# One clamp read from PSUM, and wide broadcast instructions in the text stage of a fused embedding kernel

## The chip, the cores and the metric

The kernel runs on one core of one Trainium2 chip. The metric is the device time of one execution in microseconds (us). A core has five engines that run side by side, each with its own queue of instructions, and they meet only through semaphores: TensorE (PE, matmuls into PSUM; PEld is its weight load), VectorE (DVE), ScalarE (ACT), GpSimd (POOL) and SyncE (SP, which issues DMAs).

## The reference

Four parts are computed, all in float32. Images: x is (64, 64 channels, 64, 64); for each 4 x 4 window a query made from the window's mean attends to its 16 pixels, with layer norm over the channels of both, giving 256 tokens of 64 channels per sample.

```python
q = _ln(reduce_feats, ln_q_w, ln_q_b) @ Wq.T
kv = _ln(unf, ln_kv_w, ln_kv_b) @ Wkv.T
attn = softmax(einsum('bhpd,bhpnd->bhpn', q * scale, k), axis=-1)
aggre = einsum('bhpn,bhpnd->bhpd', attn, v)
```

Text: 128 byte ids per sample, each under 64, go as one-hot vectors through three small convolutions (7, 5 and 3 taps), which gate an embedding. Each id has a wave packet with a center and four widths, evaluated at 128 positions:

```python
xd = continuous_positions[:, None, :] - center[..., None]
z = xd / width[..., None]                      # for each of 4 scales
basis = exp(-0.5 * z * z) * cos(phase[..., None] + TWO_PI * z)
semantic_field = einsum('bsp,bsd->bpd', basis_total, amps)
```

The two are joined to (64, 384, 64), then a linear attention with 16 heads (mixing) and a feed-forward layer with 16 experts, of which each token uses 2, are added.

## The kernel before, in words

The program is a sequence of blocks with a barrier of all engines between them: `constants`, `text`, `windows`, `mixing` and `experts`. In each, every engine has its own `body(i, ...)`, which `run` unrolls as a software pipeline; the order of work on an engine is the order written in its body, with explicit semaphore waits.

`text` takes 16 steps of four samples. In a step VectorE's order is: the z block, which for each sample b and scale k computes (pos - center) * inv_w as one tensor_scalar of 128x128 with two scalars per partition (L567 to L570; partitions are the 128 ids, columns the 128 positions; the trace puts it at L568); a clamp of z to +-30 over all 2048 columns (L573); the packet of the step before, four instructions (L579); the one-hot of the step after, two instructions of 64 partitions each, one per half and with an offset of one column between the halves (L586 to L588); `raised` (L593) and `frac` (L597); the small parameter instructions center, shift, width, inv_w (L603 to L612); gates, factor and amps (L617 to L624). ScalarE's order is bell (Exp), wave (Sin), two Gelus, z_sq (Square of the clamped z), the copy of the field, and small instructions; each change of function loads a table. TensorE does the embedding lookup, the convolutions and the field. GpSimd only clears three tiles at the start. SP issues, per step, ids (256 KB, every row of 2 KB to all 128 partitions, after the one-hot that read the last ones), pos (256 KB, after the z block) and a fill of the `pages` buffer (1320 KB); after its last step it issues the first image loads.

`windows` takes 32 pairs of samples, which the prediction calls rounds. VectorE's order in a round g is: four qk products (L956, each frees a k projection in PSUM); weighted(0), weighted(1), gather(0) of the pair before; score (L966), its maximum over the window, the subtraction of it (L970); gather(1); total and its reciprocal; weighted(2), gather(2), weighted(3), gather(3); and, for the next pair, the variance p_stat - mean_sq (L990) and its clamp at zero (L992). The variance shares its SBUF tile with `score`. In L992 the zero is a column of constants called `none`, broadcast over 512 columns, so the instruction has two SBUF inputs. ScalarE then takes logarithm and exponential of it (L921, L926), after the widening copies L870. TensorE's order around this is: k projections 2 and 3 (each waits for a qk product that frees its PSUM buffer), the output projection, v projections 0 and 1, the score matmuls into p_stat (L795), v projection 2, spreads (L755, which broadcast the softmax weights), the sums of squares into p_stat (L762), the query's parts, k projection 0, the matmul L840 that follows GpSimd's q_norm (L1044) and whose result ScalarE copies to qs (L914), spread, k projection 1, spread. GpSimd's order is two adds over the image (L1013, 128x1024, each followed by L1017), two smaller ones, the token, the softmax weight (L1032, L1035), w_lo and q_norm. SP loads one pair of 2 MB per round.

Of the kernel before, what the change touches and what calls it, by code (L numbers as in the profile page):

```python
# [25 lines left out]
I32 = mybir.dt.int32  # L26
U32 = mybir.dt.uint32
ACT = mybir.ActivationFunctionType
ALU = mybir.AluOpType
# [3 lines left out]
C = 64  # L33
P = 128
# [4 lines left out]
TXT_T = 128  # L39
# [33 lines left out]
def zero(nc, sems):  # L73

    with nc.Block() as block:  # L75
        @block.gpsimd
        def _(pool):
            for sem in sems:
# [4 lines left out]


F32_PARTS = [("ident", 128), ("center", 128), ("average", 128), ("mean32", 64), ("head32", 64),
             ("center4", 64), ("mask4", 128), ("byte_pos", 1), ("none", 1), ("eps", 1), ("tiny", 1),
             ("pad_place", 1), ("earlier", 36), ("row_no", 6), ("vocab", 1), ("row_of_ones", 128)]
F16_PARTS = [("ident16", 128), ("ones16", 128), ("before16", 128), ("duo_no", DUOS), ("spread16", 2 * 128)]

# [252 lines left out]
def text(nc, n):  # L342
# [4 lines left out]
    with ExitStack() as ctx:  # L347
# [3 lines left out]
        def bank(name):  # L351
# [5 lines left out]
        PAD_ROWS = PAGES * P // STEPS  # L357
        PAD1, PAD2, PAD3 = TXT_T + 6, TXT_T + 4, TXT_T + 2
        UNSCALE = 1.0 / W_SCALE
        ids = sb("ids", [P, FOUR, TXT_T], I32)  # L360
        pos = sb("pos", [P, 2, FOUR, TXT_T])

        onehot = sb("onehot", [P, FOUR, PAD1], FP16)
# [27 lines left out]
        p_c1, p_c2, p_ctx, p_field = (bank(x) for x in ("p_c1", "p_c2", "p_ctx", "p_field"))  # L391
        p_emb = [bank("p_emb0"), bank("p_emb1")]
        names = ("parts_hi parts_mid parts_done ids_in onehot_done c1_ready gelu1_done c2_ready gelu2_done ctx_ready emb_ready "
                 "gates_done loc_done gates_eased factor_done amps_done width_made width_eased shift_made params_done z_done "
                 "clamped squared bell_done rounded frac_done wave_done packet_done field_ready field_copied zeroed")
        s = {name: ctx.enter_context(nc.semaphore("t_" + name)) for name in names.split()}
        pos_in = [ctx.enter_context(nc.semaphore(f"t_pos_in{k}")) for k in range(2)]
        W = lambda name: n.w[:, W_AT[name][0]:W_AT[name][1]]
# [15 lines left out]
        with nc.Block() as block:  # L414
            @block.sync
            def _(sp):
                def body(i, u, pre, new, old, fin, out):
                    if not new:
                        return
                    wait(sp, s["onehot_done"], 2 * i)  # L420
                    sp.dma_start(ids[:, :, :].rearrange("p b t -> p (b t)"),
                                 n.in_ids[0, bass.ds(i * 512, 512)].partition_broadcast(P)).then_inc(s["ids_in"], 16)
                    wait(sp, s["z_done"], i - 1)
                    sp.dma_start(pos[:, u % 2, :, :].rearrange("p b t -> p (b t)"),
                                 n.in_pos[0, bass.ds(i * 512, 512)].partition_broadcast(P)).then_inc(pos_in[u % 2], 16)
                    sp.dma_start(n.pages[bass.ds(i * PAD_ROWS, PAD_ROWS), :].rearrange("(k p) w -> p k w", p=P),
                                 n.pad[:, :].unsqueeze(1).broadcast_to([P, PAD_ROWS // P, ROW])).then_inc(n.pages_padded, 16)

                sp.wait_ge(n.pad_made, 1)
                run(sp, body)  # L430

                for u in range(3):
                    load_pair(sp, n, u, 0)

            @block.tensor
            def _(pe):
                mm = nc.tensor.matmul

                def body(i, u, pre, new, old, fin, out):
                    if new:  # L440


                        wait(pe, s["amps_done"], i - 1)
                        wait(pe, s["loc_done"], i - 1)
                        for b in range(FOUR):
                            for part in range(3):
                                last = mm(p_emb[u % 2][:, 68 * b:68 * b + 68], onehot[:, b, 3:3 + TXT_T], emb[:, part, :],
                                          start=(part == 0), stop=(part == 2))
                        last.then_inc(s["emb_ready"], 1)
                    if old:  # L450
                        pe.wait_ge(s["gelu2_done"], i)
                        wait(pe, s["gates_done"], i - 1)
                        for q in range(2):
                            for tap in range(3):
                                last = mm(p_ctx[:, 2 * q:2 * q + 2], hidden2[:, q, tap:tap + TXT_T],
                                          n.w[:, W_AT["c3"][0] + 2 * tap:W_AT["c3"][0] + 2 * tap + 2], start=(tap == 0), stop=(tap == 2))
                        last.then_inc(s["ctx_ready"], 1)
                    if new:
                        pe.wait_ge(s["gelu1_done"], i + 1)
                        wait(pe, s["gelu2_done"], i)  # L460
                        for k in range(2):
                            for tap in range(5):
                                last = mm(p_c2[C * k:C * k + C, 0:2 * TXT_T], n.w[:, W_AT["c2"][0] + C * tap:W_AT["c2"][0] + C * tap + C],
                                          hidden1[:, k:4:2, tap:tap + TXT_T], start=(tap == 0), stop=(tap == 4), tile_position=(0, C * k))
                        last.then_inc(s["c2_ready"], 1)
                    if pre:
                        pe.wait_ge(s["onehot_done"], 2 * i + 4)
                        wait(pe, s["gelu1_done"], i + 1)
                        if isinstance(i, int) and i < 0:
                            pe.wait_ge(s["parts_done"], 3)  # L470
                            pe.wait_ge(s["zeroed"], 3)
                        for j in range(4):
                            for part in range(2):
                                last = mm(p_c1[:, :], c1[:, part, j, :], onehot[:, :, 2 * j:2 * j + TXT_T],
                                          start=(j + part == 0), stop=(j == 3 and part == 1))
                        last.then_inc(s["c1_ready"], 1)
                    if fin:
                        pe.wait_ge(s["packet_done"], 4 * (i - 1))
                        pe.wait_ge(s["amps_done"], i - 1)
                        wait(pe, s["field_copied"], i - 2)  # L480
                        for b in range(FOUR):
                            for k in range(SC):
                                last = mm(p_field[C * (b % 2):C * (b % 2) + C, P * (b // 2):P * (b // 2) + P], amps[:, (u - 2) % 4, b, :],
                                          packet[:, k, b, :], start=(k == 0), stop=(k == SC - 1), tile_position=(0, C * (b % 2)))
                        last.then_inc(s["field_ready"], 1)

                run(pe, body)
# [52 lines left out]
            def _(dve):  # L540
# [17 lines left out]
                def body(i, u, pre, new, old, fin, out):  # L558
                    if old:
# [3 lines left out]
                        wait(dve, s["squared"], i - 1)  # L563
                        wait(dve, s["frac_done"], i - 1)
                        dve.wait_ge(s["params_done"], i)
                        for b in range(FOUR):
                            for k in range(SC):  # L567
                                last = V.tensor_scalar(z[:, k, b, :], pos[:, v, b, :], center[:, v, b:b + 1], inv_w[:, v, b, k:k + 1],  # L568
                                                       ALU.subtract, ALU.mult)
                        last.then_inc(s["z_done"], 1)  # L570
                        dve.wait_ge(s["z_done"], i)

                        V.tensor_scalar(z[:, :, :, :], z[:, :, :, :], 30.0, -30.0, ALU.min, ALU.max).then_inc(s["clamped"], 1)  # L573
# [5 lines left out]
                            V.scalar_tensor_tensor(packet[:, k, :, :], bell[:, k, :, :], sw2[:, k:k + 1], wave[:, k, :, :],  # L579
                                                   ALU.mult, ALU.mult).then_inc(s["packet_done"], 1)  # L580
                    if pre:
                        dve.wait_ge(s["ids_in"], 16 * (i + 2))
                        wait(dve, s["emb_ready"], i + 1)
                        if isinstance(i, int) and i < 0:
                            dve.wait_ge(s["zeroed"], 1)
                        for half in range(2):  # L586
                            V.tensor_scalar(onehot[C * half:C * half + C, :, 3 - half:3 - half + TXT_T], ids[C * half:C * half + C, :, :],
                                            K("vocab")[C * half:C * half + C, :], None, ALU.is_equal).then_inc(s["onehot_done"], 1)  # L588
                    if old:
                        dve.wait_ge(s["clamped"], i)  # L590
                        v = (u + 1) % 2
# [36 lines left out]
            @block.gpsimd  # L628
            def _(pool):
                G = nc.gpsimd  # L630
                G.memset(onehot[:, :, :], 0.0).then_inc(s["zeroed"], 1)
                G.memset(hidden1[:, :, :], 0.0).then_inc(s["zeroed"], 1)
                G.memset(hidden2[:, :, :], 0.0).then_inc(s["zeroed"], 1)

# [9 lines left out]
def windows(nc, n):  # L644
# [3 lines left out]
    with ExitStack() as ctx:  # L648
# [71 lines left out]
        with nc.Block() as block:  # L720
# [10 lines left out]
            def _(pe):  # L731
                mm = nc.tensor.matmul

                def body(g, u, i, cur, nxt, prev, out):
# [54 lines left out]
                    if cur:  # L789

                        pe.wait_ge(s["qk_done"], 4 * g + 4)
                        pe.wait_ge(s["var_done"], g + 1)
                        for smp in range(2):
                            for p in range(NP):
                                last = mm(p_stat[32 * p:32 * p + 32, :], head32[:, 32 * smp:32 * smp + 32], qk[:, p, smp, :],  # L795
# [135 lines left out]
            def _(dve):  # L931
                V = nc.vector

                def body(g, u, i, cur, nxt, prev, out):
# [51 lines left out]
                    if nxt:  # L986
                        dve.wait_ge(s["mean_sq_done"], g + 2)
                        dve.wait_ge(s["sq_ready"], 2 * g + 4)
                        wait(dve, s["rstd_done"], g + 1)
                        V.tensor_tensor(var[:, :], p_stat[:, :], mean_sq[:, :], ALU.subtract).then_inc(s["var_done"], 1)  # L990
                        dve.wait_ge(s["var_done"], g + 2)
                        V.tensor_tensor(var[:, :], var[:, :], K("none").broadcast_to([P, CHUNK]), ALU.max).then_inc(s["var_clamped"], 1)  # L992

                run(dve, body)

# [859 lines left out]
```

## Time and profile before

| | us |
|---|---|
| median of 3 runs | 1947.13 |
| lowest, highest | 1942.85, 1948.53 |
| the profiled execution | 1944.73 |
| its span, first to last instruction | 1942.9 |

| engine | busy us | share of the span |
|---|---|---|
| PE | 1618.3 | 83% |
| PEld | 960.4 | 49% |
| DVE | 1510.0 | 78% |
| ACT | 1118.4 | 58% |
| POOL | 1089.0 | 56% |

The execution's own time holds 1.8 us around the span. The shares are means over stages with different limits, so a stage has to be read by itself. Two sides of a stage are of use: how full each engine is, and, in one step in order of time, which instruction waits and for whom. Matmuls overlap, so TensorE's busy time is not its peak rate.

### The profile page before, as it was taken

The page shows a single profiled execution, that of the slowest core. Times are in us where ns is not written, and L with a number is a line of the kernel's source. Part 1 is how long each engine was busy: PE and PEld are TensorE (multiplying, and loading weights), DVE is VectorE, ACT ScalarE, POOL GpSimd, SP SyncE. Part 2 cuts the span into 40 slices and gives each one's busy share as a digit, 9 for nine tenths or more (in the row PEclk, how much of TensorE's full clock was granted, in tenths as well). Part 3 has the DMA queues.
Part 4 walks back from the last instruction along what each step waited for, and adds up shares of the span by engine and source line. Part 5 has one row for each costly group of instructions (what it writes and reads, how often), then busy time and mean ns, then how long its engine had stood idle before and what let it go on. Part 6 is the DMA issues. An engine that isn't in the chain of part 4 may idle for free. (4 is left out here: it accounts for less than half of the span.)

```text
span 1942.9 us, 42283 instructions
## 1 busy us (share of the span) xinstructions
PE 1618.3 (83%) x12394; PEld 960.4 (49%) x12395; DVE 1510.0 (78%) x4269; ACT 1118.4 (58%) x1861; POOL 1089.0 (56%) x1260
## 2 busy tenths in 40 slices
PE   4788758998999999989678888888853899999997
PEld 2555532222222222222146666666643788888886
DVE  4999947999999999999737888878752666666664
ACT  1888855566666666666467767667621444444443
POOL 0000017677667667677213777767764677777776
PEclk9888869999999999999889999999966999999999
DMA  6566621232232232231020000000002222222221
GB/s 165 126 139 132 175 110 45 87 128 91 86 130 86 86 130 86 91 125 44 1 44 6 31 31 31 32 30 31 30 33 48 63 65 62 68 69 70 70 58 29
DMA packets 117628, 144.03 MB, mean 74 GB/s; under 512 B 16462, under 2 KB 103361, under 8 KB 113296
## 3 DMA queue, kind: packets, MB, share of 16 engines
q1 hardware_dynamic: 101136, 123.40, 22.3%
q0 software_dynamic: 16384, 19.37, 3.1%
q8 instruction: 46, 0.75, 0.2%
q14 instruction: 62, 0.51, 0.1%
HBM read 101.76 MB, written 45.09 MB: 76 GB/s over the span
## 5 line engine op out<-in xcount | busy, mean ns | idle before, releaser
L1794 POOL DMA_INDIRECT out_h<-y,x_rows x320 | 314.6, 983 | 139.6 <-issue 94.0
L1013 POOL TENSOR_TENSOR tree<-xs 128x1024 f32<-128x1024 f32 x64 | 151.4, 2365 | 255.7 <-POOLq L75 253.2
L1540 POOL DMA_INDIRECT pages<-rows,place_i x192 | 199.2, 1037 | 75.2 <-issue 74.0
L1739 ACT ACTIVATE act<-p_h 128x512 f32<-128x512 f32 x160 | 95.5, 597 | 248.8 <-PE p_h L1697 248.8
L870 ACT ACTIVATE w_wide<-p_w 128x1024 f32<-128x1024 f32 x128 | 131.2, 1025 | 180.2 <-PE p_w L755 179.1
L1771 DVE SCALAR_TENSOR_TENSOR hid<-p_h,x_rows,act 128x128 f32<-128x128 f32 x640 | 180.2, 344 | 37.1 <-ACT act L1739 30.6
L1721 PE MATMUL p_y<-w,hid_t 128*128 x1280 | 176.9, 279 | 21.4 <-issue 19.1
L1697 PE MATMUL p_h<-w,xt 128*128 x1280 | 169.3, 273 | 11.8 <-DVE hid L1771 8.8
L1721 PEld LDWEIGHTS p_y<-w,hid_t 128*128 128x128 f32 x1280 | 155.2, 190 | 39.8 <-issue 39.8
L744 PE MATMUL p_kv<-xs,wk 64*64 64x512 f32 x1024 | 141.8, 626 | 35.6 <-DVE qk L956 34.4
L941 DVE TENSOR_TENSOR w_wide<-p_kv,w_wide 128x1024 f32<-128x1024 f32 x128 | 152.9, 1215 | 18.8 <-PE p_kv L744 17.6
L956 DVE TENSOR_TENSOR qk<-p_kv,qs 128x1024 f32<-128x1024 f32 x128 | 150.6, 1215 | 10.3 <-PE p_kv L744 8.2
L947 DVE TENSOR_REDUCE agg<-w_wide 128x64 f32<-128x1024 f32 x128 | 155.6, 1216 | 2.2
L1697 PEld LDWEIGHTS p_h<-w,xt 128*128 128x128 f16 x1280 | 123.9, 97 | 34.1 <-issue 16.1
L744 PE MATMUL p_kv<-xs,wv 64*64 64x512 f32 x1024 | 135.1, 618 | 0.7 <-DVE qk L956 0.6
L1765 DVE COPY xt<-p_x 128x256 f16<-128x256 f16 x160 | 46.6, 291 | 109.0 <-PE p_x L1704 108.8
L874 ACT ACTIVATE squares<-xs 128x2048 f32<-128x2048 f32 x64 | 126.3, 1973 | 0.0
L1032 POOL TENSOR_TENSOR weight<-ex,rstd 128x512 f32<-128x512 f32 x32 | 41.0, 1280 | 132.0 <-ACT ex L889 132.0
L1710 PE MATMUL p_ht<-f,hid 128*128 128x128 f32 x640 | 98.1, 276 | 0.5 <-DVE hid L1771 0.5
L1743 ACT ACTIVATE hid_t<-p_ht 128x512 f32<-128x512 f32 x160 | 95.5, 597 | 3.6 <-PE p_ht L1710 1.4
L1017 POOL TENSOR_TENSOR tree<-tree 128x512 f32<-128x512 f32 x64 | 91.3, 1426 | 5.0
L744 PEld LDWEIGHTS p_kv<-xs,wk 64*64 64x64 f32 x1024 | 29.1, 133 | 118.6 <-issue 118.5
(289 smaller groups left out, 3929.7 us busy)
## 6 DMA issues: line engine op xcount, KB each, us to landing
xs<-in_x SPq DMA_DIRECT2D x32, 2048.0 KB, 7.7
pages<-pad SPq DMA_DIRECT2D x16, 1320.0 KB, 9.6
x_rows<-pages SPq DMA_DIRECT2D x160, 132.0 KB, 2.2
out_h<-y,x_rows POOLq DMA_INDIRECT x320, 2.2
ids<-in_ids SPq DMA_DIRECT2D x16, 256.0 KB, 5.6
pos<-in_pos SPq DMA_DIRECT2D x16, 256.0 KB, 3.5
pages<-rows,place_i POOLq DMA_INDIRECT x192, 2.4
raw<-in_w SPq DMA_DIRECT2D x4, 512.0 KB, 8.2
```

The source lines that it names most:

```text
L744: last = mm(p_out[C * par:C * par + C, CHUNK * smp:CHUNK * smp + CHUNK], matrix[rows, rows], window_order(xs[rows, slot, chunk(p, par)]), ...
L870: A(w_wide[:, 2 * both:2 * both + 2, smp, :], p_w[:, :].rearrange("p (k x) -> p k x", k=2), ACT.Copy).then_inc(s["wide_copied"], 1)
L874: A(squares[:, :], xs[:, un, HALF * par:HALF * par + HALF], ACT.Square).then_inc(s["squared"], 1)
L941: V.tensor_tensor(w_p, p_kv[p % 2][:, :], w_p, ALU.mult).then_inc(s["wv_done"], 1)
L947: V.tensor_reduce(agg[:, :, WC * p:WC * p + WC], w_wide[:, p, :, :].rearrange("p s (w k) -> p s w k", k=WIN), X, ALU.add).then_inc(s["redu ...
L956: V.tensor_tensor(qk[:, p, :, :].rearrange("p s (w k) -> p s w k", k=WIN), p_kv[p % 2][:, :].rearrange("p (s w k) -> p s w k", s=2, k=WIN) ...
L1013: G.tensor_tensor(tree1[:, :].rearrange("p (y rowx) -> p y rowx", rowx=128), halves[:, rows, 0, :], halves[:, rows, 1, :], ALU.add).then_i ...
L1540: G.indirect_dma_start(out=n.pages, out_offset=bass.IndirectOffsetOnAxis(ap=place_i[:, (u - 8) % 4, r:r + 1], axis=0), in_=rows[:, (u - 8) ...
L1697: last = mm(p_h[v][:, 2 * P * je:2 * P * je + 2 * P], xt[:, v, je // 2, :], n.w12[:, bass.ds(e, 1), part, :, :].rearrange("p o w h -> p (o ...
L1721: last = mm(p_y[:, P * (je // 2):P * (je // 2) + P], hid_t[:, v, je, :], n.w[:, bass.ds(e * C + W_AT["w3"][0], C)].unsqueeze(1).broadcast_ ...
L1771: last = V.scalar_tensor_tensor(hid[:, v, je, :], by_expert(p_h[v])[:, je, 1, :], rows[:, u, je // 2, at:at + 1].bitcast(FP32), act1[:, v, ...
L1794: nc.gpsimd.indirect_dma_start(out=out_rows, out_offset=bass.IndirectOffsetOnAxis(ap=rows[:, uo, j, ROW_NO:ROW_NO + 1], axis=0), in_=y[:, ...
```

## The change

In the windows stage the variance is written back to p_stat in PSUM, and the clamp reads it from there with an immediate 0.0 and writes the SBUF tile. The column `none` goes. TensorE's score matmuls, which overwrite p_stat, wait for the clamp instead of the subtraction.

In the text stage the 16 instructions of the z block become two: `away` = pos - center for all four samples, and z = away * inv_w for all scales, with broadcasts. A wait stands between them. pos is reloaded after `away` and not after z. The ids tile gets a column more per sample; its lower and upper partitions are loaded by two DMAs of 64 partitions with the offset of one column, and the spare column holds -1, which matches no id, so that one instruction makes the whole one-hot. Two small memsets on GpSimd write the -1 ahead of the others.

```diff
-        ids = sb("ids", [P, FOUR, TXT_T], I32)
+        IDS_W = TXT_T + 1
+        ids = sb("ids", [P, FOUR, IDS_W], I32)
+        away = sb("away", [P, FOUR, TXT_T])
...
-                    wait(sp, s["onehot_done"], 2 * i)
-                    sp.dma_start(ids[:, :, :].rearrange("p b t -> p (b t)"),
-                                 n.in_ids[0, bass.ds(i * 512, 512)].partition_broadcast(P)).then_inc(s["ids_in"], 16)
-                    wait(sp, s["z_done"], i - 1)
+                    wait(sp, s["onehot_done"], i)
+                    for half in range(2):
+                        sp.dma_start(ids[C * half:C * half + C, :, 1 - half:1 - half + TXT_T],
+                                     n.in_ids[0, bass.ds(i * 512, 512)].partition_broadcast(C).rearrange("p (b t) -> p b t", b=FOUR)).then_inc(s["ids_in"], 16)
+                    wait(sp, s["away_done"], i - 1)
...
-                        for b in range(FOUR):
-                            for k in range(SC):
-                                last = V.tensor_scalar(z[:, k, b, :], pos[:, v, b, :], center[:, v, b:b + 1], inv_w[:, v, b, k:k + 1],
-                                                       ALU.subtract, ALU.mult)
-                        last.then_inc(s["z_done"], 1)
+                        V.tensor_tensor(away[:, :, :], pos[:, v, :, :], center[:, v, :].unsqueeze(2).broadcast_to([P, FOUR, TXT_T]),
+                                        ALU.subtract).then_inc(s["away_done"], 1)
+                        dve.wait_ge(s["away_done"], i)
+                        V.tensor_tensor(z[:, :, :, :], away[:, :, :].unsqueeze(1).broadcast_to([P, SC, FOUR, TXT_T]),
+                                        inv_w[:, v, :, :].rearrange("p b k -> p k b").unsqueeze(3).broadcast_to([P, SC, FOUR, TXT_T]),
+                                        ALU.mult).then_inc(s["z_done"], 1)
...
-                        for half in range(2):
-                            V.tensor_scalar(onehot[C * half:C * half + C, :, 3 - half:3 - half + TXT_T], ids[C * half:C * half + C, :, :],
-                                            K("vocab")[C * half:C * half + C, :], None, ALU.is_equal).then_inc(s["onehot_done"], 1)
+                        V.tensor_scalar(onehot[:, :, 2:2 + IDS_W], ids[:, :, :], K("vocab"), None, ALU.is_equal).then_inc(s["onehot_done"], 1)
...
+                for half in range(2):
+                    G.memset(ids[C * half:C * half + C, :, TXT_T * half:TXT_T * half + 1], -1).then_inc(s["ids_edged"], 1)
+                pool.wait_ge(s["ids_edged"], 2)
...
-                        pe.wait_ge(s["var_done"], g + 1)
+                        pe.wait_ge(s["var_clamped"], g + 1)
...
-                        V.tensor_tensor(var[:, :], p_stat[:, :], mean_sq[:, :], ALU.subtract).then_inc(s["var_done"], 1)
+                        V.tensor_tensor(p_stat[:, :], p_stat[:, :], mean_sq[:, :], ALU.subtract).then_inc(s["var_done"], 1)
                         dve.wait_ge(s["var_done"], g + 2)
-                        V.tensor_tensor(var[:, :], var[:, :], K("none").broadcast_to([P, CHUNK]), ALU.max).then_inc(s["var_clamped"], 1)
+                        V.tensor_scalar(var[:, :], p_stat[:, :], 0.0, None, ALU.max).then_inc(s["var_clamped"], 1)
```

The mixing stage has the same text in both kernels.

## Rows read from the trace of the kernel before

**Rows 1.** Busy time by stretch (us), then granted clock, DMA share, GB/s; text, then windows.

```profile
50.00:100.00 50.00, 40.10 (x276) 27.95 (x274) 49.22 (x129) 41.72 (x56) 0.00 (x0) 0.81 0.58 127
500.00:600.00 100.00, 91.65 (x726) 23.53 (x724) 96.04 (x94) 64.11 (x88) 68.13 (x54) 1.00 0.26 93
```

**Rows 2.** Groups of instructions by line: busy us, mean ns, idle before; VectorE, text stage.

```profile
L568 DVE TENSOR_SCALAR z<-pos,wave_center,inv_w 128x128 f32<-128x128 f32 x256 | 66.9, 339 | 0.5 <-issue 0.3
L597 DVE SCALAR_TENSOR_TENSOR frac<-raised,z 128x2048 f32<-128x2048 f32 x16 | 36.7, 2293 | 0.6
L573 DVE TENSOR_SCALAR z<-z 128x2048 f32<-128x2048 f32 x16 | 19.6, 1227 | 0.5
L587 DVE TENSOR_SCALAR onehot<-ids,f 64x512 f16<-64x512 int32 x32 | 15.4, 480 | 9.5 <-DMA ids<-in_ids 9.0
```

**Rows 3.** One text step in order of time: start us, us, engine, line, [idle before].

```profile
165.23 4.18 DVE L568 TENSOR_SCALAR z<-pos,wave_center,inv_w 128x128 f32<-128x128 f32 x16
169.44 1.23 DVE L573 TENSOR_SCALAR z<-z 128x2048 f32<-128x2048 f32 x1
170.70 1.91 ACT L520 ACTIVATE z_sq<-z 128x2048 f32<-128x2048 f32 x1 [1.90 <-DVE z L573]
173.23 0.99 DVE L587 TENSOR_SCALAR onehot<-ids,f 64x512 f16<-64x512 int32 x2
174.26 1.68 DVE L593 TENSOR_SCALAR raised<-z,shift 128x512 f32<-128x512 f32 x4
175.97 2.29 DVE L597 SCALAR_TENSOR_TENSOR frac<-raised,z 128x2048 f32<-128x2048 f32 x1
176.48 1.28 ACT L503 ACT_TABLE_LOAD   x1
179.65 2.64 DVE L568 TENSOR_SCALAR z<-pos,wave_center,inv_w 128x128 f32<-128x128 f32 x10
```

**Rows 4.** Single lines: duration ns min/median/max, first and last start us, forms.

```profile
L992 DVE TENSOR_TENSOR score<-score,f x32: 691/2366/2786, 293.5 to 932.5; 128x512 f32<-128x512 f32 x32
L970 DVE TENSOR_TENSOR score<-score,top x32: 691/692/695, 305.8 to 943.6; 128x512 f32<-128x512 f32 x32
L990 DVE TENSOR_TENSOR score<-p_stat,mean_sq x32: 671/680/692, 292.7 to 931.8; 128x512 f32<-128x512 f32 x32
```

**Rows 5.** One round of the windows stage in order of time.

```profile
600.36 0.68 DVE L990 TENSOR_TENSOR score<-p_stat,mean_sq 128x512 f32<-128x512 f32 x1
600.54 2.35 POOL L1013 TENSOR_TENSOR tree<-xs 128x1024 f32<-128x1024 f32 x1
601.07 2.37 DVE L992 TENSOR_TENSOR score<-score,f 128x512 f32<-128x512 f32 x1
...
604.72 2.22 PE L744 MATMUL p_kv<-xs,wk 64*64 64x512 f32 x16 [1.12 <-DVE qk L956]
...
621.63 2.37 DVE L992 TENSOR_TENSOR score<-score,f 128x512 f32<-128x512 f32 x1
...
622.01 0.47 ACT L914 ACTIVATE qs<-p_q,bq 128x256 f32<-128x256 f32 x1 [1.68 <-PE p_q L840]
...
625.27 2.22 PE L744 MATMUL p_kv<-xs,wk 64*64 64x512 f32 x16 [1.12 <-DVE qk L956]
```

**Rows 6.** The last round with a clamp, in order of time.

```profile
915.44 2.22 PE L744 MATMUL p_kv<-xs,wk 64*64 64x512 f32 x16 [1.12 <-DVE qk L956]
...
932.50 0.69 DVE L992 TENSOR_TENSOR score<-score,f 128x512 f32<-128x512 f32 x1
...
933.42 2.35 DVE L956 TENSOR_TENSOR qk<-p_kv,qs 128x1024 f32<-128x1024 f32 x2 [0.23 <-ACT qs L914]
...
935.07 1.95 PE L744 MATMUL p_kv<-xs,wk 64*64 64x512 f32 x16
```

**Rows 7.** The tile ids: who waited (us, times), and time to landing.

```profile
  DMA ids<-in_ids: 9.0, 3
DMA to landing us min/median/max: 3.9/5.6/8.2
```

More of the change, by code:

```diff
@@ L85 @@
 F32_PARTS = [("ident", 128), ("center", 128), ("average", 128), ("mean32", 64), ("head32", 64),
-             ("center4", 64), ("mask4", 128), ("byte_pos", 1), ("none", 1), ("eps", 1), ("tiny", 1),
+             ("center4", 64), ("mask4", 128), ("byte_pos", 1), ("eps", 1), ("tiny", 1),
              ("pad_place", 1), ("earlier", 36), ("row_no", 6), ("vocab", 1), ("row_of_ones", 128)]
@@ L393, in text @@
         names = ("parts_hi parts_mid parts_done ids_in onehot_done c1_ready gelu1_done c2_ready gelu2_done ctx_ready emb_ready "
-                 "gates_done loc_done gates_eased factor_done amps_done width_made width_eased shift_made params_done z_done "
-                 "clamped squared bell_done rounded frac_done wave_done packet_done field_ready field_copied zeroed")
+                 "gates_done loc_done gates_eased factor_done amps_done width_made width_eased shift_made params_done away_done z_done "
+                 "clamped squared bell_done rounded frac_done wave_done packet_done field_ready field_copied zeroed ids_edged")
         s = {name: ctx.enter_context(nc.semaphore("t_" + name)) for name in names.split()}
@@ L466, in body @@
                     if pre:
-                        pe.wait_ge(s["onehot_done"], 2 * i + 4)
+                        pe.wait_ge(s["onehot_done"], i + 2)
                         wait(pe, s["gelu1_done"], i + 1)
@@ L581, in body @@
                     if pre:
-                        dve.wait_ge(s["ids_in"], 16 * (i + 2))
+                        dve.wait_ge(s["ids_in"], 32 * (i + 2))
                         wait(dve, s["emb_ready"], i + 1)
                         if isinstance(i, int) and i < 0:
+                            dve.wait_ge(s["ids_edged"], 2)
                             dve.wait_ge(s["zeroed"], 1)
-                        for half in range(2):
-                            V.tensor_scalar(onehot[C * half:C * half + C, :, 3 - half:3 - half + TXT_T], ids[C * half:C * half + C, :, :],
-                                            K("vocab")[C * half:C * half + C, :], None, ALU.is_equal).then_inc(s["onehot_done"], 1)
+                        V.tensor_scalar(onehot[:, :, 2:2 + IDS_W], ids[:, :, :], K("vocab"), None, ALU.is_equal).then_inc(s["onehot_done"], 1)
                     if old:
```

## The prediction

> **What bounds the kernel now.** I read the table by stretches first. In the text stage VectorE is busy 49.2 of 50 us, ScalarE 41.7 and TensorE 40.1 [rows 1]; in the windows stage VectorE is busy 96.0 of 100 us, TensorE 91.7, ScalarE 64.1 and GpSimd 68.1 [rows 1]. Both stages that the diff touches have VectorE full, the second with TensorE close behind. Nothing in mixing or experts is edited, so I leave their time alone. Then I read one step of each stage in order of time, since a share does not say what is late next.
>
> The text step from one z block to the next lasts 179.65 - 165.23 = 14.42 us [rows 3], and VectorE has no named wait in it. ScalarE waits 1.90 us for the clamped z, and for frac from 177.76, when its table load ends, to 178.26 [rows 3]: 2.4 us of room.
>
> The windows stage repeats 31 times between the 32 clamps (first at 293.5, last at 932.5 us [rows 4]), 639.0 / 31 = 20.61 us each. The row to see is the clamp, L992. It writes 128x512 floats like L970, which takes 691 to 695 ns; but the clamp goes from 691 to 2786 ns with a median of 2366 [rows 4]. In the trace it starts at 601.07, 0.53 us after GpSimd's 2.35 us add began, and ends at 603.44; GpSimd's add ends at 602.89 [rows 5]. It stands still until GpSimd is through and then runs for some 0.55 us. One clamp of the 32 has no GpSimd add after q_norm: the last, at 932.50, and it took 0.69 us [rows 6]. So 31 clamps pay 2.37 - 0.69 = 1.68 us each for GpSimd's company. The instruction before it, L990, reads p_stat in PSUM and one SBUF tensor, and takes 671 to 692 ns in all 32 cases [rows 4], though GpSimd's add began under it (at 600.54, with L990 running from 600.36 to 601.04 [rows 5]).
>
> **The change, windows stage.** The subtraction writes p_stat instead of score: same shape, 0.68 us. The clamp becomes one input from PSUM and a constant. Nearest row: L990, 0.68 us with GpSimd running. Bounds: 0.48 us (L587, a tensor_scalar of 512 columns, 480 ns [rows 2]) and 2.37 us, if it stays blocked. I take 0.68, since the source is PSUM as in L990. VectorE then reaches qk 2.37 - 0.68 = 1.69 us earlier. TensorE's score matmuls now wait for the clamp instead of the subtraction of the round before; that is one instruction later in the chain that ends before the first of the four qk, and the matmuls wait for the fourth qk: cost 0.
>
> The Trainium skill, page "SBUF — State Buffer", section "SBUF: two separate sides", says that VectorE and GpSimd share a port pair as an exclusive lock, taken by a VectorE instruction with two SBUF inputs or in a two-port mode. The old clamp has two SBUF inputs, and its 2366 ns agree; by this rule the new one takes no lock, and the sum is the one below.
>
> What is late next? The wait of qk at the end of the chain. I follow the TensorE projection that waits for qk: it starts at 604.72 and again at 625.27 [rows 5], 20.55 us later, and the second time it waited 1.12 us for qk. So it was free at 624.15. qk itself can't start before ScalarE's qs, 622.01 + 0.47 = 622.48, plus some 0.06; a qk product takes 2.35 / 2 = 1.18 us [rows 6], so the first is done at 623.72. The VectorE way gives 621.63 + 0.68 = 622.31, which is no longer last. So TensorE goes on at 624.15 and the round is 624.15 - 604.72 = 19.43 us, 1.12 less than 20.55. The last round, which has the short clamp already, bears this out: 935.07 - 915.44 = 19.63 us [rows 6], 0.92 less than 20.55; there VectorE waited 0.23 us for qs and TensorE not at all for qk. Two ways to one gain, 1.12 and 0.92; measured from the mean round of 20.61 they are 1.18 and 0.98. I take 1.08, the middle of these: 31 x 1.08 = 33.5 us. Ends: 0 if the clamp stays blocked, 31 x 1.69 = 52 us if nothing else were late.
>
> **The change, text stage.** Removed are 16 tensor_scalar of 128x128, each 339 ns [rows 2] but overlapped: from the first to the start of the next instruction 169.44 - 165.23 = 4.21 us [rows 3]. Added are a 128x512 tensor_tensor with a broadcast (L970 has this form: 0.69 us [rows 4]) and a 128x2048 one with two SBUF inputs (L597 is one: 2.293 us [rows 2]), and a wait between them, which costs 0.03 us as between L990 and L992 (601.04 to 601.07 [rows 5]), as does the next. Sum 0.69 + 2.29 + 0.06 = 3.04 us, a gain of 1.17. No row has the wide one's two broadcasts. Bounds: 1.23 us (L573, 2048 elements from one input [rows 2]) and 4.59 us, twice L597, if each element took twice as long. I take 2.29, since L970's broadcast costs no more per column than a plain input. GpSimd has no work in this stage [rows 1], so nothing can block the two.
>
> Against this part speaks the Trainium skill's "VectorE: DVE Perf Modes", section "Mode 2×_2P — use both read ports for one tensor": fp32 tensor_scalar in SBUF may run at two elements per cycle, tensor_tensor at one. The rows agree (2048 elements: 1.227 us in L573, 2.293 in L597 [rows 2]), but 16 short ones cost 4.21 us. The same rule makes the clamp from PSUM 0.68 and not 0.48; that 0.2 us would be lost to qs.
>
> The two onehot instructions take 174.26 - 173.23 = 1.03 us [rows 3]; one of 128x516 integers is 0.52 (480 ns [rows 2] and the gap), gain 0.51. Bounds of the gain: 0.31 if its odd inner length of 129 makes it as slow as L970 (0.69), and 0.55 without a gap.
>
> The step becomes 14.42 - 1.17 - 0.51 = 12.74 us on VectorE. ScalarE: z_sq starts 1.17 earlier, at 169.53, and its third table load ends at 177.76 - 1.17 = 176.59; frac ends at 178.26 - 1.68 = 176.58 [rows 3]. They meet, so ScalarE, with 12.0 us of its own work, is not yet the bound. TensorE's 40.1 of 50 us [rows 1] is 11.6 us per step, under 12.74. Gain: 16 z blocks x 1.17 = 18.7, 13 onehots in full flow x 0.51 = 6.6, together 25.3 us.
>
> The ids DMA becomes two on SP, of 128 KB each, in runs of 512 bytes for 2 KB ones. Now it lands 3.9 to 8.2 us after issue [rows 7]; in the flow it is issued when the onehots are done (174.26 [rows 3]) and needed a step later, so 12.7 - 8.2 leaves 4 us of cover. Without cover, in the first three steps VectorE waits 9.0 us for ids in all [rows 7]. The second issue delays pos and the pages transfer behind it on SP by one issue; both are read a step or more later. pos and pages go out earlier, after away instead of z. Lateness of the first three transfers: between -1 and +4 us; I take +0.3. GpSimd's two small memsets stand ahead of its first memset, while VectorE splits the weights before the first onehot: cost 0, and some 0.2 us if that cover were gone. Text total: 25 us. Its ends: 18.7 - 16 x 2.30 + 6.6 = -11.5 us with the wide multiply at 4.59 us, and 42 with it at 1.23; the second is out, as no tensor_tensor here has two elements per column time.
>
> **Sum.** The profiled execution took 1944.7 us (span 1942.9); 1944.7 - 33.5 - 25 = 1886.2, so **1886 us**. The median before is 1947.1, three runs between 1942.9 and 1948.5, so this execution was typical, 0.1% low. About 0.3% (6 us) is what a measurement of this kernel can tell from no change.
>
> **Rivals.**
>
> - A, only VectorE counts in the windows: 52 + 25 = 77, 1868 us. For it: 96% busy. Against: qs at 622.48 and the last round. Chance 0.08.
> - B, the text gain goes: ScalarE or the late ids takes the end of the step, or the wide multiply costs 3.4 us, halfway between 2.29 and 4.59, and the gain is some 6 us and not 25. For it: ScalarE and VectorE meet within 0.01 us in my sum. 1944.7 - 33.5 - 6 = 1905 us. Chance 0.13.
> - C, the change doesn't do what it says in the windows: a clamp reading PSUM still stands still behind GpSimd, or the write into PSUM is slow (1 us more would eat the gain). 1944.7 - 25 = 1920 us. Against: L990 in all its 32 cases. Chance 0.07.
> - D, the gain in both places is gone, within 6 us of before: chance 0.03.
> - E, slower. The windows round is near TensorE-bound, so a lower granted clock decides. TensorE is busy 91.7 of 100 us at a granted 1.00 [rows 1], thus 18.8 us per round; in the text stage, 80% busy, it was granted 0.81 [rows 1], a mix of the 2.4 and 1.2 GHz levels. If the windows fell to 0.85, near the text stage's, the round would be 19.43 + 18.8 x (1/0.85 - 1) = 22.7 us, 2.1 more than now, and 1944.7 + 31 x 2.1 - 25 = 1985. It decides from 21.4 us on, a clock of 0.905. Against it: the stretch with fewer gaps has the higher clock, and the change takes gaps out. Chance 0.04.
>
> The forecast has 0.65, with its own range of 1874 to 1898 (windows gain 28 to 40, text 20 to 28).
>
> **How the numbers follow.** The 80% range takes the forecast, A and most of B: 1866 to 1909. Faster by over 0.3%: 0.65 + 0.08 + 0.13 + 0.07 = 0.93; within: 0.03; slower: 0.04.
>
> **What would show it.** Right: the clamp at 0.66 to 0.70 us in all 32, qk waiting for ScalarE's qs some 0.2 us, TensorE's 1.12 us wait for qk gone, a round of 19.4 to 19.6 us; the z pair at 3.0 us, text step 12.7 to 12.9, ScalarE's wait before z_sq down to 0.7 us. Wrong: a clamp over 1 us, VectorE waiting for ids in the flow, a wide multiply over 2.5 us, a granted clock under 0.95 in the windows, or a changed time of mixing and experts.

## The result, and the profile after

| | us |
|---|---|
| before, median of 4 (lowest, highest) | 1945.61 (1942.85, 1948.53) |
| after, median of 4 (lowest, highest) | 1879.41 (1878.29, 1880.31) |
| after / before, 95% interval | 0.9663 (0.9647 to 0.9679) |
| the profiled execution of after, its span | 1880.31, 1878.5 |

The kernel is 66 us faster. The forecast was 1886 us, 7 us too high, and inside the range of 1866 to 1909. Between the two profiled spans lie 64.4 us. The barriers on SP give the stages. This is the view of one source line at a time for the kernel after; behind the three durations stand the start of the first and the last instruction.

```profile
L416 SPq EVENT_SEMAPHORE  x1: 17/17/17, 248.6 to 248.6; - x1
...
L75 SPq EVENT_SEMAPHORE  x2: 17/17/17, 251.1 to 907.4; - x2
...
L726 SPq EVENT_SEMAPHORE  x1: 17/17/17, 903.8 to 903.8; - x1
```

And the same of the kernel before:

```profile
L414 SPq EVENT_SEMAPHORE  x1: 17/17/17, 274.1 to 274.1; - x1
...
L75 SPq EVENT_SEMAPHORE  x2: 17/17/17, 276.7 to 973.0; - x2
...
L720 SPq EVENT_SEMAPHORE  x1: 17/17/17, 969.4 to 969.4; - x1
```

Windows went from 969.4 - 276.7 = 692.7 us to 903.8 - 251.1 = 652.7, a gain of 40.0. Text, counted from the barrier after the constants (22.0 and 21.8 us), went from 252.1 to 226.8, a gain of 25.3. Mixing (518.5 and 518.9) and experts (451.4 and 452.2) stayed where they were, each within 1 us. The prediction had 33.5 and 25.

The stretches, in the columns of [rows 1]; the first is text, the second windows:

```profile
50.00:100.00 50.00, 43.74 (x304) 29.92 (x304) 49.24 (x85) 46.69 (x63) 0.00 (x0) 0.84 0.67 155
500.00:600.00 100.00, 96.81 (x768) 25.00 (x764) 93.59 (x99) 68.39 (x94) 72.25 (x57) 1.00 0.28 105
```

In the windows TensorE went from 91.7 to 96.8 of 100 us and VectorE from 96.0 to 93.6: the bound changed engines. The granted clock stayed at 1.00, the upper of the two levels. In text VectorE stays full with 85 instructions in place of 129, ScalarE went from 41.7 to 46.7 of 50 us, and the clock is 0.84 where it was 0.81.

The edited lines of the windows stage, in the form of [rows 4]:

```profile
L998 DVE TENSOR_SCALAR score<-p_stat x32: 691/691/692, 267.3 to 866.4; 128x512 f32<-128x512 f32 x32
L996 DVE TENSOR_TENSOR p_stat<-p_stat,mean_sq x32: 687/690/705, 266.6 to 865.7; 128x512 f32<-128x512 f32 x32
```

The clamp takes 691 to 692 ns in all 32 cases, where the median was 2366 [rows 4]. The subtraction takes 0.01 us more now that it writes PSUM. Between the clamps lie (866.4 - 267.3) / 31 = 19.33 us, before 20.61. One round in order of time, to be laid beside [rows 5]:

```profile
574.57 0.69 DVE L996 TENSOR_TENSOR p_stat<-p_stat,mean_sq 128x512 f32<-128x512 f32 x1
574.83 2.36 POOL L1019 TENSOR_TENSOR tree<-xs 128x1024 f32<-128x1024 f32 x1
...
575.30 0.69 DVE L998 TENSOR_SCALAR score<-p_stat 128x512 f32<-128x512 f32 x1
...
575.75 0.47 ACT L920 ACTIVATE qs<-p_q,bq 128x256 f32<-128x256 f32 x1 [1.68 <-PE p_q L846]
...
576.35 2.35 DVE L962 TENSOR_TENSOR qk<-p_kv,qs 128x1024 f32<-128x1024 f32 x2 [0.37 <-ACT qs L920]
...
577.93 2.02 PE L750 MATMUL p_kv<-xs,wk 64*64 64x512 f32 x16
...
594.75 0.69 DVE L998 TENSOR_SCALAR score<-p_stat 128x512 f32<-128x512 f32 x1
```

GpSimd's add begins under the subtraction as before, but the clamp no longer stands still behind it. VectorE now waits for ScalarE's qs, and TensorE's projection at 577.93 waits for nothing, where it waited 1.12 us for qk [rows 5]. The next clamp comes 594.75 - 575.30 = 19.45 us later.

The text stage, VectorE's lines, in the form of [rows 4]:

```profile
L569 DVE TENSOR_TENSOR away<-pos,wave_center x16: 681/682/693, 35.8 to 227.2; 128x512 f32<-128x512 f32 x16
L572 DVE TENSOR_TENSOR z<-away,inv_w x16: 2291/2292/2293, 36.5 to 227.9; 128x2048 f32<-128x2048 f32 x16
L591 DVE TENSOR_SCALAR onehot<-ids,f x16: 481/484/493, 25.9 to 209.2; 128x516 f16<-128x516 int32 x16
```

One step in order of time, against [rows 3]:

```profile
139.23 0.68 DVE L569 TENSOR_TENSOR away<-pos,wave_center 128x512 f32<-128x512 f32 x1
...
139.95 2.29 DVE L572 TENSOR_TENSOR z<-away,inv_w 128x2048 f32<-128x2048 f32 x1
...
142.27 1.23 DVE L577 TENSOR_SCALAR z<-z 128x2048 f32<-128x2048 f32 x1
...
143.53 1.91 ACT L523 ACTIVATE z_sq<-z 128x2048 f32<-128x2048 f32 x1 [0.62 <-DVE z L577]
...
146.07 0.48 DVE L591 TENSOR_SCALAR onehot<-ids,f 128x516 f16<-128x516 int32 x1
...
146.46 1.67 DVE L596 TENSOR_SCALAR raised<-z,shift 128x512 f32<-128x512 f32 x4
148.17 2.29 DVE L600 SCALAR_TENSOR_TENSOR frac<-raised,z 128x2048 f32<-128x2048 f32 x1
149.31 1.28 ACT L506 ACT_TABLE_LOAD   x1
150.60 2.56 ACT L506 ACTIVATE wave<-frac,phase 128x512 f32<-128x512 f32 x4
151.85 0.68 DVE L569 TENSOR_TENSOR away<-pos,wave_center 128x512 f32<-128x512 f32 x1
```

The z block is 142.27 - 139.23 = 3.04 us where it was 4.21. From the start of onehot to the next instruction it is now 146.46 - 146.07 = 0.39 us where it was 1.03 [rows 3]. The step is 151.85 - 139.23 = 12.62 us where it was 14.42. ScalarE starts wave at 150.60, just as its table load ends (149.31 + 1.28); frac had ended at 150.46.

### The profile page after: what moved, and what is told of

It is laid out like the page before. It is cut to its first block and busy times, and to the rows that moved or that the text cites. A ratio compares the mean times of both kernels' runs of the same rounds, so it can differ in the third digit from the quotient of the medians.

```text
span 1878.5 us, 42065 instructions
## 1 busy us (share of the span) xinstructions
PE 1606.2 (86%) x12394; PEld 954.5 (51%) x12395; DVE 1433.4 (76%) x4029; ACT 1120.5 (60%) x1861; POOL 1078.0 (57%) x1262
## 5 line engine op out<-in xcount | busy, mean ns | idle before, releaser
L1019 POOL TENSOR_TENSOR tree<-xs 128x1024 f32<-128x1024 f32 x64 | 151.4, 2366 | 230.2 <-POOLq L75 227.6
L750 PE MATMUL p_kv<-xs,wv 64*64 64x512 f32 x1024 | 139.9, 623 | 0.9 <-DVE qk L962 0.6
L750 PE MATMUL p_kv<-xs,wk 64*64 64x512 f32 x1024 | 135.5, 612 | 1.1 <-DVE qk L962 0.9
L1023 POOL TENSOR_TENSOR tree<-tree 128x512 f32<-128x512 f32 x64 | 81.7, 1276 | 5.0
L768 PE MATMUL p_stat<-squares,f 128*32 128x512 f32 x512 | 69.6, 615 | 7.8 <-ACT squares L880 7.0
```

The source lines that it names most:

```text
L750: last = mm(p_out[C * par:C * par + C, CHUNK * smp:CHUNK * smp + CHUNK], matrix[rows, rows], window_order(xs[rows, slot, chunk(p, par)]), ...
L1019: G.tensor_tensor(tree1[:, :].rearrange("p (y rowx) -> p y rowx", rowx=128), halves[:, rows, 0, :], halves[:, rows, 1, :], ALU.add).then_i ...
```

## The experiments

Each of the eight ran with the kernel before on the same chip (medians 1944.09 us for the first four, 1943.68 for the last four, which ran on another chip). The two questions: do the two parts add up and what frees the clamp (the first four), and what is late next, in windows and in text (the other four).

**The windows part alone.** The kernel before with this and nothing else:

```diff
-pe.wait_ge(s["var_done"], g + 1)
+pe.wait_ge(s["var_clamped"], g + 1)
...
-V.tensor_tensor(var[:, :], p_stat[:, :], mean_sq[:, :], ALU.subtract).then_inc(s["var_done"], 1)
+V.tensor_tensor(p_stat[:, :], p_stat[:, :], mean_sq[:, :], ALU.subtract).then_inc(s["var_done"], 1)
...
-V.tensor_tensor(var[:, :], var[:, :], K("none").broadcast_to([P, CHUNK]), ALU.max).then_inc(s["var_clamped"], 1)
+V.tensor_scalar(var[:, :], p_stat[:, :], 0.0, None, ALU.max).then_inc(s["var_clamped"], 1)
```

> The kernel before with the windows part of the change alone (variance written to p_stat, clamp read from PSUM, TensorE waits for the clamp). Theory: the two parts are independent, and the windows stage has the 40.0 us that it had in the trace after (barrier to barrier 692.7 us before, 652.7 after); so 1945.6 - 40 = 1906 us, every clamp at 0.69 us, a round of 19.4 us. Rival: part of the 40 us came from the shifted start of the stage or of the image loads by the shorter text stage; then over 1912 us.

Measured: 1903.95 us (1902.47 to 1904.98), ratio 0.9793 (0.9758 to 0.9828). Windows took 652.8 us, as in the kernel after, and text 250.8.

**The text part alone.** The kernel after with the lines above put back (and the column `none`).

> The kernel after with the windows part undone (variance in SBUF, clamp as a tensor_tensor with the constant column). Theory: text stage barrier to barrier 226.8 us instead of 252.1, so 1945.6 - 25.3 = 1920 us, the clamp back at a median of 2.37 us. Rival as in the windows-only run: the sum of the two gains is not the whole; then outside 1916 to 1924 us.

Measured: 1919.06 us (1917.93 to 1923.08), ratio 0.9875 (0.9837 to 0.9912). Text took 228.0 us, windows 692.6, as before. The clamp is back at a median of 2377 ns. The two gains, 40.1 and 25.0 us of the medians, make 65 of the 66: the parts add up. Neither changes the other's stage by more than the stages scatter: in the four profiled executions with the text stage of before it took 250.8 to 252.1 us.

**A clamp from PSUM that keeps its two inputs.** Like the windows part alone, but with the constant's column as second input:

```diff
-V.tensor_scalar(var[:, :], p_stat[:, :], 0.0, None, ALU.max).then_inc(s["var_clamped"], 1)
+V.tensor_tensor(var[:, :], p_stat[:, :], K("none").broadcast_to([P, CHUNK]), ALU.max).then_inc(s["var_clamped"], 1)
```

> The kernel before with the variance written to p_stat, and the clamp still a tensor_tensor with the broadcast constant column as second input, read from p_stat. One input from PSUM, one from SBUF. Port theory (only two SBUF inputs make VectorE wait for GpSimd): 0.69 us in every round and the whole 40 us, 1906 us. Rival, the constant operand or the two-input form was the cost: the clamp stays over 2 us in most rounds and the time near 1945 us.

**A clamp from SBUF with an immediate.** The kernel before, with one line changed; source and target are in SBUF:

```diff
-V.tensor_tensor(var[:, :], var[:, :], K("none").broadcast_to([P, CHUNK]), ALU.max).then_inc(s["var_clamped"], 1)
+V.tensor_scalar(var[:, :], var[:, :], 0.0, None, ALU.max).then_inc(s["var_clamped"], 1)
```

> The kernel before with the clamp as a tensor_scalar with an immediate 0.0, the variance still in SBUF. Port theory with the rule that an instruction in a two-port mode takes the shared pair too (the Trainium skill, page SBUF - State Buffer, section SBUF: two separate sides): the clamp waits for GpSimd's add, which has some 1.85 us left when it comes, and then runs 0.3 to 0.5 us, so 2.1 to 2.4 us in most rounds, and the time 1938 to 1946 us. Rival, one SBUF input is enough to be free of GpSimd: 0.48 us in every round and 1906 us or a little less.

Measured for the first: 1904.16 us (1903.6 to 1905.04), ratio 0.9796 (0.9761 to 0.983), windows 651.8. For the second: 1933.92 (1932.22 to 1937.63), ratio 0.9949 (0.9933 to 0.9966), windows 682.9. The clamp of the two-input kernel, by its line:

```profile
L992 DVE TENSOR_TENSOR score<-p_stat,f x32: 691/692/692, 292.9 to 891.5; 128x512 f32<-128x512 f32 x32
```

The clamp of the immediate in SBUF:

```profile
L992 DVE TENSOR_SCALAR score<-score x32: 427/2109/2503, 292.1 to 921.7; 128x512 f32<-128x512 f32 x32
```

One clamp of that kernel in order of time:

```profile
656.11 0.68 DVE L990 TENSOR_TENSOR score<-p_stat,mean_sq 128x512 f32<-128x512 f32 x1
656.29 2.35 POOL L1013 TENSOR_TENSOR tree<-xs 128x1024 f32<-128x1024 f32 x1
...
656.83 2.09 DVE L992 TENSOR_SCALAR score<-score 128x512 f32<-128x512 f32 x1
...
658.72 1.33 POOL L1017 TENSOR_TENSOR tree<-tree 128x512 f32<-128x512 f32 x1
```

The two cases settle it. Two inputs cost nothing as long as one is in PSUM (692 ns); one input in SBUF stands still behind GpSimd like two (656.83 + 2.09 = 658.92, GpSimd's add ends at 658.64). So the move of the source to PSUM makes the gain, and the change of form adds nothing to it (1903.95 us against 1904.16). The immediate in SBUF takes 0.43 us only in two of its 32 cases, the second and the last. In the others it ends some 0.28 us after GpSimd's add, where the old clamp ended 0.55 us after it, and 30 x 0.27 = 8.1 us are most of the 9.8 that its windows gained. At 1933.92 us it is faster than the 1938 to 1946 expected. The Trainium skill, "SBUF — State Buffer", section "SBUF: two separate sides", says that VectorE and GpSimd share a port pair that one of them holds as a lock, and that a VectorE instruction takes it also in a two-port mode, not only with two SBUF inputs. The 2109 ns agree.

That the company is GpSimd's add shows in the kernel before where VectorE came first. Its second clamp took 0.69 us, and GpSimd's q_norm, which began under it, took 1.19 us where its median is 0.73:

```profile
311.83 0.69 DVE L992 TENSOR_TENSOR score<-score,f 128x512 f32<-128x512 f32 x1
311.91 1.19 POOL L1044 TENSOR_TENSOR q_norm<-q_cent,q_square 128x256 f32<-128x256 f32 x1
```

Not every VectorE instruction between two SBUF tiles is held up. The gather, a sum over the window, reads and writes SBUF too; at 599.22 us in the kernel before it ran beside GpSimd's w_lo (598.63 to 599.82), and none of its 128 cases is slow:

```profile
L947 DVE TENSOR_REDUCE agg<-w_wide x128: 1207/1216/1250, 322.0 to 965.4; 128x64 f32<-128x1024 f32 x128
```

**One more clamp.** The kernel after, with a clamp of p_stat in place ahead of the clamp, and the wait for it:

```diff
+V.tensor_scalar(p_stat[:, :], p_stat[:, :], 0.0, None, ALU.max).then_inc(s["var_more"], 1)
+dve.wait_ge(s["var_more"], 1 * (g + 1) + 1)
```

> The kernel after with one more clamp of p_stat in place per round on VectorE (same result, 0.72 us more VectorE work on the way to qk). TensorE theory: after the change VectorE waits 0.37 us for qs and the first qk is done some 0.35 us before TensorE comes to it, together 0.7 us of slack, so the round stays at 19.4 to 19.5 us and the time is 1879 to 1883 us. Rival, VectorE is still the bound (93 to 94 of 100 us busy): 31 x 0.72 = 22 us more, 1901 us.

**Two more clamps.** The same twice.

> The same with two more clamps (1.44 us). TensorE theory: 0.7 us of it is slack, the rest is paid, 31 x 0.72 = 22 us, 1902 us, and TensorE's wait for qk is back at some 0.7 us. Rival, VectorE is the bound: 1879 + 45 = 1924 us.

Measured: 1887.53 us (1885.36 to 1889.57), ratio 0.9706 (0.9687 to 0.9725), windows 660.5; and 1910.2 us (1908.49 to 1912.18), ratio 0.9822 (0.9804 to 0.984), windows 684.1. One more clamp is 0.72 us of VectorE's time per round (from 618.65 to 619.38 in its trace). The first cost 660.5 - 652.7 = 7.8 us, 0.25 per round; the second 23.6 us, 0.76 per round, its whole price. The waits, in us, times, longest; the kernel after from 362 to 862 us:

```profile
PE p_q L846 <- POOL q_norm L1050: 7.7, 25, 0.4
...
DVE qk L962 <- ACT qs L920: 10.2, 26, 0.5
```

One more clamp, from 400 to 850 us:

```profile
PE p_kv L750 <- DVE qk L962: 2.3, 13, 0.2
```

Two more clamps, the same stretch:

```profile
PE p_kv L750 <- DVE qk L962: 19.2, 22, 1.0
```

In the kernel after VectorE has 10.2 / 26 = 0.39 us of room per round, which is its wait for qs. The first added clamp uses that room up: the wait for qs is gone. TensorE's wait for qk is back in 13 of the 23 rounds, 2.3 / 13 = 0.18 us each. By what it cost the room is 0.72 - 0.25 = 0.47 us. The second has no room left. Both expectations were too low, since they gave the room as 0.7 us: 1887.5 lies between 1883 and the 1901 of a full VectorE, and 1910.2 between 1902 and 1924, each nearer to the first. So after the change VectorE alone doesn't set the round; by the waits TensorE and the chain through q_norm, p_q and qs do, and VectorE is 0.4 to 0.5 us behind. No run shortened that chain. After one more clamp the two engines are level, 95.6 and 95.8 of 100 us busy.

**The z block alone.** The kernel after with ids, its DMA and the one-hot as before:

```diff
-IDS_W = TXT_T + 1
+IDS_W = TXT_T
...
-V.tensor_scalar(onehot[:, :, 2:2 + IDS_W], ids[:, :, :], K("vocab"), None, ALU.is_equal).then_inc(s["onehot_done"], 1)
+for half in range(2):
+    V.tensor_scalar(onehot[C * half:C * half + C, :, 3 - half:3 - half + TXT_T], ids[C * half:C * half + C, :, :],
+                    K("vocab")[C * half:C * half + C, :], None, ALU.is_equal).then_inc(s["onehot_done"], 1)
```

> The kernel after with the one-hot as before: one ids DMA of 256 KB, two instructions of 64 partitions, no spare column. Theory: a step is 0.62 us longer (13 steps in flow, +8 us), but VectorE's waits for ids in the first three steps go from 13.0 back to 9.0 us (-4 us): 1879.4 + 4 = 1883 us, ids waits 9 to 10 us. Rival, the 4 us more of waiting come from reaching the waits earlier and not from the split DMA: then waits stay near 13 us and the time is 1887 us.

Measured: 1884.71 us (1883.42 to 1886.99), ratio 0.9692 (0.9674 to 0.971). Text took 234.4 us, so the one-hot part is worth 7.6 us in the kernel after. VectorE's waits for ids come to 10.1 us, near the 9 to 10 expected and not to the rival's 13:

```profile
  DMA ids<-in_ids: 10.1, 3
DMA to landing us min/median/max: 3.1/3.3/7.9
```

The third one-hot, which starts when its ids are there, before, with the z block alone, and after:

```profile
42.87 1.00 DVE L587 TENSOR_SCALAR onehot<-ids,f 64x512 f16<-64x512 int32 x2 [0.18 <-DMA ids<-in_ids]
...
42.57 1.00 DVE L590 TENSOR_SCALAR onehot<-ids,f 64x512 f16<-64x512 int32 x2 [1.44 <-DMA ids<-in_ids]
...
44.57 0.49 DVE L591 TENSOR_SCALAR onehot<-ids,f 128x516 f16<-128x516 int32 x1 [4.49 <-DMA ids<-in_ids]
```

So the split DMA brings the third ids 2.0 us later. The rest of the added waiting is VectorE reaching its waits earlier.

**Late fills.** The kernel after, but the first three fills of `pages` (1320 KB each) are not issued in the first three steps. SP issues them at the end of the text stage, behind the loads of the first images:

```diff
+                    if isinstance(i, int) and i < LATE:
+                        return
                     pad_pages(sp, i)
...
                 for u in range(3):
                     load_pair(sp, n, u, 0)
+                for i in range(LATE):
+                    pad_pages(sp, i)
```

> The kernel after with the first three fills of the pages buffer (1320 KB each) moved from the first three steps to behind the image loads at the end of the text stage. Theory: ids wait in the DMA queue behind these fills (issue at 34.95, there at 44.5 us), so without them they land 3 to 4 us after issue and 8 of the 13 us of waiting go: 1871 us. Rival 1: ids are late by their own transfer, then 1879 us. Rival 2: the image loads or the fills come late at the stage's end and give it back: 1875 us or more, with a longer gap before the first clamp.

Measured: 1872.24 us (1869.96 to 1875.74), ratio 0.9633 (0.9614 to 0.9651). The kernel after had 1879.41 us (1878.29 to 1880.31) and 0.9663 (0.9647 to 0.9679). Text took 220.3 us, 6.5 less, windows 652.1. The tile ids, who waited and the time to landing, first in the kernel after:

```profile
  DMA ids<-in_ids: 13.0, 3
DMA to landing us min/median/max: 3.1/3.6/9.0
```

With late fills:

```profile
  PE p_emb L459: 4.6, 2
  DMA ids<-in_ids: 0.3, 1
DMA to landing us min/median/max: 2.9/3.1/3.5
```

The 13.0 us of waiting for ids in the first steps are gone, and the longest landing falls from 9.0 to 3.5 us. Of these 12.7 us, 4.6 come back as a wait for TensorE's p_emb matmuls, which was hidden behind ids; of the other 8.1 the stage gained 6.5. The loads of ids were late because fills of 1320 KB were issued ahead of them. Whether they waited in SP's queue or shared the DMA engines with the fills, this run doesn't separate. This kernel is some 7 us faster than the kernel after: the two ranges of runs don't meet, though they were not timed side by side and the intervals of the two ratios overlap a little, so it rests on the stage's 6.5 us as well.

## Why the prediction was right, and where it was off

**The clamp.** Right: 0.69 us in all 32 cases, by the rule from L990, that an instruction with a PSUM source isn't held up. The two-input and the immediate kernels show that the source is the cause. A slip: the prediction counted 31 slow clamps and one fast, the last; the second one, at 311.83 us, took 0.69 us too, so 30 were slow.

**The size of the windows gain.** This term was mis-sized: 31 x 1.08 = 33.5 us, measured 40.0, or 1.29 per round. The prediction had two ways to it. The path of TensorE gave a round of 19.43 us, and the trace after has 19.45. The last round gave 19.63. I took the middle of their gains, 1.08, and it should have been the path's, 1.18 against the mean round. The last round is no round of the flow, since no image is left for GpSimd to add; why it was 0.2 us longer wasn't tested. The rest are two things that the mean hid. The first interval between clamps fell from 18.37 to 15.72 us, 2.65 in place of 1.08; the first clamp had been the longest, 2.79 us, so 2.10 of it were standing still. Of the other thirty before, most lasted 20.51 to 20.67 us, two 20.71 and 20.76, five 20.85 to 20.90 and one 22.00; after, the first takes 20.40 and the others 19.33 to 19.58. The mean goes from 20.69 to 19.45, 1.24 each. That makes 2.65 + 30 x 1.24 = 39.9. Why some rounds of before were 0.3 us longer wasn't tested.

**What is late next.** Right in kind: TensorE's wait for qk gone, VectorE waiting for qs, and no gain beyond that. Its size was 0.39 us per round on average, not 0.2, which was again read from the last round. It gives a second way to the round's gain: 1.68 us of standing still, less 0.39, is 1.29, near the 1.24 of the thirty rounds.

**The z block.** Right to the hundredth: 3.04 us of 3.04, with 0.68 and 2.29. The broadcast in two directions costs nothing over a plain input, so the bound of 4.59 us is out. 16 x 1.17 = 18.7 us.

**The one-hot.** Under-sized: 0.51 us, measured 1.03 - 0.39 = 0.64. The prediction added a gap behind the instruction, but in [rows 3] the instructions of a line overlap (0.99 us for two, 1.03 to the next), and a single one lets its successor start after 0.39 us. It also counted 13 steps, but the one-hot is shorter in all 16: in the three that wait for ids, too, the next instruction starts 0.40 us after it and not 1.04. So the term was 6.6 us and should have been 16 x 0.64 = 10.2.

**The lateness of the first ids.** This step failed. It put +0.3 us on a range of -1 to +4, and the waits for ids rose from 9.0 [rows 7] to 13.0 us: +4.0, its upper end. The kernel with the z block alone has 10.1. In the trace after SP takes 2.88 us over the second pair of ids issues, from 26.41 us, behind the first fill of `pages`; before, its single issue there took 0.89. One issue in 512-byte runs takes 0.60 us or more, a 2 KB one 0.33 or more. So the second fill goes out later, and the third ids behind it land 1.7 us later (44.57 against 42.87). The two issues of that fill, before and after:

```profile
28.45 0.46 SPq L426 DMA_DIRECT2D pages<-pad  x1
...
29.99 0.43 SPq L429 DMA_DIRECT2D pages<-pad  x1
```

The late fills show what the waits hang on: with no fill ahead, they are 0.3 us. The prediction saw that the second issue delays the fill, but not that the next ids come behind that fill; it had no term for these 1320 KB, nor for VectorE coming to these waits earlier. That the later fill is what delays the third ids is read from the order of the issues, and no run moved the second issue alone.

So the text's 25 us, against 25.3, came out by luck, by two errors that cancel: the lateness was 3.7 us too small, and the one-hot 3.6 us. With the measured terms the sum is 18.7 + 10.2 - 4.0 = 24.9 us. The 0.4 us that are left are within the scatter of the stage (250.8 to 252.1 us before).

**The rivals.** A (VectorE alone counts, 52 us in the windows) fell: 40.0, and the one added clamp costs 0.25 us and not 0.72. B (the text gain goes) fell: 25.3, though ScalarE is now the last before wave, 0.14 us behind frac, where the sum had 0.01. C (the clamp still stands still) fell at 691 ns. The kernel with the immediate in SBUF shows what it would have cost: had the source stayed in SBUF, the gain of the windows would have been 9.8 us. D fell with them. E (a lower granted clock) fell: 1.00 in the windows of every kernel shown here, and a little higher in text.

## What to carry to other kernels

A VectorE instruction whose inputs are in SBUF can stand still beside GpSimd, and no wait in the profile says so: its own duration grows. Compare its median with its minimum. Here the clamp did stand still, with one SBUF input and with two, and the gather did not. When the input can stay in PSUM, the clamp runs in either form. The gain from a stall is the stall less the room to the next wait, read from a round in the flow and not from the last round or an average of ways. Before a small load is split, ask what large transfer stands ahead of it in its queue.

## What was not expected of the hardware

- A one-input clamp from SBUF to SBUF with an immediate takes 427 ns at its minimum for 128x512 floats, and 2109 at the median beside GpSimd; the same from PSUM takes 691 to 692 ns in all 32 cases. The one that is slower at its best is the better one here.
- After GpSimd's add ends, the two-input clamp needs 0.55 us more and the one-input clamp 0.28.
- The standing still goes both ways: GpSimd's q_norm takes 0.73 us at the median and took 1.19 when VectorE's clamp had begun before it.
- A VectorE instruction that has two broadcasts over 2048 elements (2.29 us) takes as long as one with plain inputs.
- On SP, issuing an ids transfer took at least 0.60 us in 512-byte runs and at least 0.33 in 2 KB runs, and at most 2.08 and 2.72, in the steps in which the fills of `pages` were moving.
